# No direct scores in the fill: first keys stacked through two queues, W_proj's extra columns summed by GpSimd

### Which function is being tuned?

```python
x = x + conv(ln_c(x))                      # x: 8 x 32 x 32 x 384, so 1024 tokens of 384 per core
#   conv: q, k, v = split(x @ W_qkv); 12 heads of 32
#         attn = softmax(q k^T / sqrt(32))
#         gw = softmax(q gp^T / softplus(t)); attn *= gw gw^T
#         attn /= attn.sum(axis=queries) + 1e-8;  out = (attn v) @ W_proj
t = x + (gelu(ln_t(x) @ kron(fc_1, fc_2).T) @ kron(proj_1, proj_2).T)
```

### Which lines change?

The direct scores go; all tiles use stacked parts. Head 0's keys are stacked by SyncE and ScalarE, its queries in two halves, and head 3's stacking moves behind the fill. "m" leaves TensorE, with its two inputs' loads: GpSimd multiplies W_proj by fc's factor and sums by twelves; VectorE gives the row sum for the centring. The first group weights go through in two halves, copied out by VectorE instead of ScalarE. SIDE's entries in the fill get other steps, stack_g of head 0 comes before the log-sum rows in SyncE's order, and GpSimd's two subtractions for fc1 move into the fill's steps.

```diff
-    ("v", 0, 0, over(0, 3)), ("g", 0, 0, (4,)), ("g", 0, 1, (5,)), ("q", 1, 0, over(6, 2)),
-    ("lse", 0, 0, (8,)), ("v", 0, 1, over(8, 3)), ("q", 1, 1, over(11, 2)), ("m", 0, 0, (13,)), ("logit", 1, 0, (14,)), ("logit", 1, 1, (16,)),
+    ("v", 0, 0, over(0, 3)), ("g", 0, 0, (3,)), ("v", 0, 1, over(3, 2)), ("g", 0, 1, (5,)),
+    ("q", 1, 0, over(5, 3)), ("lse", 0, 0, (8,)), ("q", 1, 1, over(8, 5)), ("logit", 1, 0, (14,)), ("logit", 1, 1, (16,)),
...
-CENTRE_AT = 7
+CENTRE_AT, W_PART_STEPS, W_CENTRE_STEP, FC1_AT = 3, 7, 5, 9
...
+            sp.dma_start(f2_s[:, :], fc2).then_inc(wproj_in, 16)
+            sp.dma_start(wproj[:, :, 0:DIM], w_proj).then_inc(wproj_in, 16)
             sp.dma_start(wqkv[:, 1:GROUPS, :, :, :], w_qkv[:, 1:GROUPS, :, :, :]).then_inc(qkv_in, 16)
-            for dst, src in ((f2_s[:, :], fc2), (f2_blocks[:, :, :], fc2_blocks), (w_proj_t_raw, w_proj_t),
-                             (wproj[:, :, 0:DIM], w_proj), (w_last[:, 0:DIM], w_proj_last), (p1_s[:, :, :], p1),
+            for dst, src in ((w_last[:, 0:DIM], w_proj_last), (p1_s[:, :, :], p1),
                              (p2_s[:, :], p2_blocks)):
...
-            sp.wait_ge(qk0_hi, qk0_count("k", 1))
-            stack_k(0, (0, 2))
-            sp.wait_ge(qk0_lo, qk0_count("k", 1))
-            stack_k(0, (1,))
-            sp.wait_ge(qk0_hi, qk0_count("q", 1))
-            stack_q(0, (0, 1))
-            sp.wait_ge(qk0_lo, qk0_count("q", 1))
-            stack_q(0, (2,))
-            for hd in range(1, HG):
+            def stack_first_q(half, signal):
+
+                cols = slice(half * CH, (half + 1) * CH)
+                sp.wait_ge(qk0_hi, qk0_count("q", half))
+                for r, part in enumerate((q_hi, q_hi, q_lo)):
+                    if part is q_lo:
+                        sp.wait_ge(qk0_lo, qk0_count("q", half))
+                    sp.dma_start(q_st[HEAD_DIM * r:HEAD_DIM * (r + 1), 0, cols].bitcast(F32),
+                                 part[rows_of(0), cols].bitcast(F32)).then_inc(signal, 16)
+
+            def stack_both(hd):
                 stack_q(hd)
                 stack_k(hd)
+
+            stack_first_q(0, first_in)
+            sp.wait_ge(qk0_hi, qk0_count("k", 1))
+            stack((k_hi, k_lo, k_hi), k_st, rows_of(0), 0, first_in, (0,))
+            sp.wait_ge(qk0_lo, qk0_count("k", 1))
+            stack((k_hi, k_lo, k_hi), k_st, rows_of(0), 0, first_in, (1,))
+            stack_first_q(1, stacked[0])
+            for hd in (1, 2):
+                stack_both(hd)
...
-                jobs.append((max(split_step("g", g, PIECES - 1) + 1.5,
+                jobs.append((max(split_step("g", g, PIECES - 1) + (1.5 if g > 0 else 1.1),
                                   TT * (hd - G_SLOTS) + TT + LAG + 0.5), stack_g, hd))
...
-            jobs.append((side_done("m", 0, 0) + 1.3, load_last, 0))
+            jobs.append((LAG + 0.4, load_last, 0))
+            jobs.append((LAG + 0.2, stack_both, HG - 1))
...
-            rest_of_fc1(1)
-            rest_of_fc1(3)
-            pool.wait_ge(fc1_ok, 3)
...
+            def w_part(n):
+
+                if n == 0:
+                    pool.wait_ge(wproj_in, 16 * 2)
+                    pool.wait_ge(xt_mm, TT)
+                    pool.tensor_tensor(w_blocks, wproj[:, :, 0:DIM].rearrange("p k (j i) -> p k j i", i=KIN),
+                                       f2_s[:, :].unsqueeze(1).unsqueeze(1).broadcast_to([P, KC, KRON, KIN]),
+                                       ALU.mult).then_inc(w_part_step, 1)
+                    return
+                pool.wait_ge(w_part_step, n)
+                m = wproj[:, :, DIM:WIDE]
+                if n == 1:
+                    pool.tensor_tensor(w_halves, w_rows[:, :, 0:6], w_rows[:, :, 6:12], ALU.add).then_inc(w_part_step, 1)
+                elif n == 2:
+                    pool.tensor_tensor(w_thirds, w_halves[:, :, 0:3], w_halves[:, :, 3:6], ALU.add).then_inc(w_part_step, 1)
+                elif n == 3:
+                    pool.tensor_tensor(w_pair, w_thirds[:, :, 0], w_thirds[:, :, 1], ALU.add).then_inc(w_part_step, 1)
+                elif n == 4:
+                    pool.tensor_tensor(m, w_pair.rearrange("p (k j) -> p k j", k=KC),
+                                       w_thirds[:, :, 2].rearrange("p (k j) -> p k j", k=KC), ALU.add).then_inc(w_part_step, 1)
+                elif n == 5:
+                    pool.wait_ge(centred_ok, 3)
+                    pool.tensor_tensor(w_mean[:, :], w_sum[:, :], f2_mean[:, :].broadcast_to([P, KC]),
+                                       ALU.mult).then_inc(w_part_step, 1)
+                else:
+                    pool.tensor_tensor(m, m, w_mean[:, :].unsqueeze(2).broadcast_to([P, KC, KRON]),
+                                       ALU.subtract).then_inc(wide_ok, 1)
...
+                if s == 0:
+                    pool.wait_ge(g_rec, 1)
+                    weigh_g(0, slice(0, NT // 2))
+                    pool.wait_ge(g_ok, 1)
+                    rest_of_fc1(1)
+                    pool.wait_ge(fc1_ok, 2)
+                if s == CENTRE_AT + 1:
+                    for n in range(W_CENTRE_STEP, W_PART_STEPS):
+                        w_part(n)
+                if s == FC1_AT:
+                    pool.wait_ge(lse_ok, 1)
+                    rest_of_fc1(3)
+                    pool.wait_ge(fc1_ok, 3)
                 if s in GW_NORM:
                     g = GW_NORM.index(s)
-                    pool.wait_ge(g_rec, g + 1)
-                    pool.tensor_tensor(gw[:, :, 0:GP_NUM], gw[:, :, 0:GP_NUM],
-                                       grec[:, :].unsqueeze(2).broadcast_to([P, NT, GP_NUM]), ALU.mult).then_inc(g_ok, 1)
+                    pool.wait_ge(g_rec, g + 2)
...
-            take_qk0("k", 1)
-            take_qk0("q", 1)
-            take_q0_whole(1)
             act.wait_ge(t_dve, 1)
             act.activation(tpar[:, 2:3], tpar[:, 1:2], ACT.Exp).then_inc(t_exp, 1)
             act.wait_ge(t_exp, 1)
             act.activation(tpar[:, 3:4], tpar[:, 2:3], ACT.Ln, bias=1.0).then_inc(t_act, 1)
+            take_qk0("k", 1)
+            act.wait_ge(qk0_hi, qk0_count("k", 1))
+            act.dma_start(k_st[2 * HEAD_DIM:SPLIT, 0, :].bitcast(F32), k_hi[0:HEAD_DIM, :].bitcast(F32)).then_inc(first_in, 16)
+
+            def exp_g(these):
+                act.activation(gw[:, these, 0:GP_NUM], gw[:, these, 0:GP_NUM], ACT.Exp, scale=tpar[:, 6:7]).then_inc(g_exp, 1)
+
+            take_qk0("q", 1)
+            act.mul(q_src[:, CH:TOK], ps[:, qk0_bank("q", 1), :], SCALE).then_inc(q0_whole, 1)
+            act.wait_ge(logit0_ok, 1)
+            act.wait_ge(t_dve, 4)
+            exp_g(slice(0, NT // 2))
...
+                    act.wait_ge(wide_ok, 1)
+                    act.wait_ge(xt_mm, TT)
+                if j == 3:
+
                     act.wait_ge(fc1_ok, 3)
-                    act.wait_ge(xt_mm, TT)
                 if j >= RING:
...
-            direct_scores(0, 0)
             qk0("q", 4)
-            direct_scores(0, 1).then_inc(s_mm, 1)
+            pe.wait_ge(gp_in, 16)
+            pe.wait_ge(q0_whole, 1)
+            pe.wait_ge(qk0_lo, qk0_count("k", 1))
+            logits(0, 0, LOGIT_BANKS[0]).then_inc(logit0_mm, 1)
             qk0("q", 6)
-            for s in (1, 2):
-                direct_scores(s, 0)
-                direct_scores(s, 1).then_inc(s_mm, 1)
-            pe.wait_ge(gp_in, 16)
-            for part in range(NC):
-
-                pe.wait_ge(q0_whole, part + 1)
-                pe.wait_ge(qk0_lo, len(QK0) - 1 + part)
-                logits(0, part, LOGIT_BANKS[part]).then_inc(logit0_mm, 1)
...
-                if s < DIRECT:
-                    return
-                if t == 0 or s == DIRECT:
-                    pe.wait_ge(stacked[h], 6 * 16 * (g + 1))
+                if s == 0:
+                    pe.wait_ge(first_in, 6 * 16)
+                elif t == 0 or s == TT // NC:
+                    pe.wait_ge(stacked[h], stacked_by(hd))
...
+                if s == 0:
+
+                    pe.wait_ge(q0_whole, NC)
+                    logits(0, 1, LOGIT_BANKS[1]).then_inc(logit0_mm, 1)
...
+            for n in range(len(QK0) - 1):
+                rest_of_qk0(n)
+            dve.wait_ge(t_act, 1)
+            dve.scalar_tensor_tensor(tpar[:, 4:5], tpar[:, 0:1], 0.0, tpar[:, 3:4], ALU.max, ALU.add).then_inc(t_dve, 1)
+            dve.wait_ge(t_dve, 2)
+            dve.tensor_scalar(tpar[:, 5:6], tpar[:, 4:5], SCALE, None, ALU.mult).then_inc(t_dve, 1)
+            dve.wait_ge(t_dve, 3)
+            dve.reciprocal(tpar[:, 6:7], tpar[:, 5:6]).then_inc(t_dve, 1)
+            dve.wait_ge(const_ok, 1)
+            take_logits0(0)
+            dve.wait_ge(q0_whole, NC)
+            dve.tensor_tensor(q_lo[:, CH:TOK], q_src[:, CH:TOK], q_hi[:, CH:TOK].bitcast(F32),
+                              ALU.subtract).then_inc(qk0_lo, 1)
...
+                elif what == "g" and g == 0:
+                    wait_turn(dve, what, g, part)
```

(99 more changed lines are left out.)

8 lines of the change are left out of this document (removed).

### Where does the old version spend its time?

How to read it: one execution, slowest core, us unless ns; L and a number is a source line. 1 busy time by engine, 2 the same in 40 slices (tenths; PEclk the granted TensorE clock), 3 DMA queues, 4 the chain that set the end, 5 groups by cost and what they waited for, 6 DMA issues and landing times.

```text
span 339.5 us, 6274 instructions; the slowest of 8 cores (334.9 to 339.5 us)
## 1 busy us (share of the span) xinstructions
PE 323.6 (95%) x2065; PEld 213.1 (63%) x2065; DVE 269.4 (79%) x510; ACT 255.6 (75%) x396; POOL 164.4 (48%) x376
## 2 busy tenths in 40 slices
PE   8999888998999999999999989999999999999895
PEld 7878677655756566667675755666566564554662
DVE  4527975698899999989889989899998996565932
ACT  2335995587889989888887889899999996551682
POOL 5480440445574585346665635845534545542400
PEclk9999997699999999999999999999999999999999
DMA  7799725006007334350230553048022040000022
GB/s 183 197 288 261 166 66 125 1 3 139 18 2 177 73 93 111 84 121 2 68 88 1 122 127 90 24 96 186 15 62 50 3 102 11 15 2 12 1 84 103
DMA packets 14290, 28.62 MB, mean 84 GB/s; under 512 B 4370, under 2 KB 9138, under 8 KB 14130
## 3 DMA queue, kind: packets, MB, share of 16 engines
q1 hardware_dynamic: 13250, 26.92, 32.1%
q10 hardware_dynamic: 1008, 1.30, 1.4%
HBM read 6.08 MB, written 1.57 MB: 23 GB/s over the span
## 4 chain that ended last, share of the span: by engine, by line
PE 74%; DVE 11%; issue 6%; ACT 5%; SPq 1%; POOL 1%; DMA 1%; DVEq 0%; POOLq 0%; ACTq 0%
PE ps L968 12%; PE ps L949 11%; PE ps L995 11%; PE ps L930 11%; DVE neg_s L1207 5%; PE ps L869 5%; DVE attn L1226 4%; PE ps L786 3%; PE ps L877 3%; ACT neg_s L709 2%; PE ps L795 2%; PE ps L1059 2%; PE ps L1071 2%; PE ps L1085 2%; PE ps L902 1%
## 5 line engine op out<-in xcount | busy, mean ns | idle before, releaser
L1226 DVE CUSTOM_DVE_ANT_0 attn<-ps,attn 128x1024 f32<-128x1024 f32 x96 | 117.2, 1220 | 31.6 <-PE ps L968 29.6
L709 ACT ACTIVATE neg_s<-neg_s,neg_max 128x1024 f32<-128x1024 f32 x96 | 110.5, 1152 | 28.3 <-DVE neg_s L1207 25.9
L1207 DVE TENSOR_SCALAR_CACHE_REDUCE neg_s<-ps 128x1024 f32<-128x1024 f32 x96 | 116.1, 1215 | 2.2 <-PE ps L930 2.2
L698 ACT ACTIVATE attn<-ps 128x1024 f32<-128x1024 f32 x96 | 97.6, 1016 | 13.2 <-PE ps L949 12.8
L564 POOL TENSOR_TENSOR crec<-csum,minus_one 128x1 f32<-128x1 f32 x96 | 52.6, 548 | 87.3 <-DVE csum L1226 87.0
L968 PE MATMUL ps<-gb_st,ga_st 96*128 96x512 f32 x192 | 71.7, 454 | 1.4 <-DMA gb_st<-g_hi 1.0
L930 PE MATMUL ps<-k_st,q_st 96*128 96x512 f32 x186 | 64.3, 427 | 4.6 <-DVE neg_s L1207 4.5
L949 PE MATMUL ps<-q_st,k_st 98*128 98x512 f32 x192 | 63.8, 414 | 1.9 <-DVE csum L1226 1.5
L995 PE MATMUL ps<-attn,vc 128*32 128x256 f32 x768 | 52.7, 390 | 0.4 <-POOL vc L573 0.4
L930 PEld LDWEIGHTS ps<-k_st,q_st 96*128 96x128 f32 x186 | 31.1, 191 | 24.9 <-DVE neg_s L1207 20.9
L949 PEld LDWEIGHTS ps<-q_st,k_st 98*128 98x128 f32 x192 | 34.4, 192 | 17.9 <-ACT attn L698 8.5
(11 more groups left out here) (118 smaller groups left out, 342.4 us busy)
## 6 DMA issues: line engine op xcount, KB each, us to landing
k_st<-k_hi SPq DMA_DIRECT2D x24, 128.0 KB, 2.4
q_st<-q_hi SPq DMA_DIRECT2D x24, 128.0 KB, 2.3
ga_st<-g_hi SPq DMA_DIRECT2D x24, 128.0 KB, 2.3
gb_st<-g_hi SPq DMA_DIRECT2D x24, 128.0 KB, 2.3
k_st<-k_lo SPq DMA_DIRECT2D x12, 128.0 KB, 2.4
q_st<-q_lo SPq DMA_DIRECT2D x12, 128.0 KB, 2.4
ga_st<-g_lo SPq DMA_DIRECT2D x12, 128.0 KB, 2.3
gb_st<-g_lo SPq DMA_DIRECT2D x12, 128.0 KB, 2.3
```

Source lines behind the costliest of these rows:

```text
L698: act.activation(attn[:, j % RING, :], wide(st_bank(j)), ACT.Exp).then_inc(st_exp, 1)
L709: act.activation(neg_s[:, s % COPIES, :], neg_s[:, s % COPIES, :], ACT.Exp, bias=neg_max[:, s:s + 1], scale=-1.0, accum_out=row_sum[:, s:s ...
L1207: dve.tensor_scalar(neg_s[:, s % COPIES, :], wide(s_bank(s)), -1.0, 3.4e38, ALU.mult, ALU.min, accum_out=neg_max[:, s:s + 1]).then_inc(s_m ...
L1226: dve.tensor_tensor_reduce(a, wide(gg_bank(j)), a, 1.0, 1e-8, ALU.mult, ALU.add, csum[:, j:j + 1]).then_inc(a_ok, 1)
```

### How long did it take before?

| what | value |
|---|---|
| time, median of 3 (lowest to highest) | 338.79 us (338.3 to 339.05) |
| the profiled execution: its time, and its span on the slowest core (5) | 341.35 us, 339.5 us |
| spans of the eight cores | 334.9 to 339.5 us |
| busy: PE, DVE, ACT, POOL | 95%, 79%, 75%, 48% |
| chain of waits, PE's share; DVE's | 74%; 11% |
| core 5, granted clock from 55 to 60 us, from 60 to 65 us | 0.55, 0.50 (1.00 on the seven others) |
| core 5, log-sum rows issued by SyncE | 44.95 to 47.18 us |
| direct scores on the chain, core 5 from 15 to 75 us | 0.89 + 0.89 + 2.94 us |
| k_st copies landing, 10 to 60 us (median) | 3.1 us from k_hi, 2.8 us from k_lo |

### What was predicted before the run?

VectorE was taken to set the pace in the fill, before tile 0 meets its group weights. Gains of 0.8 us there and about 1.7 from the extra columns gave 338.8 - 2.5 = 336.3 us, range 333.2 to 339.4.

### Did it help?

The kernel now needs 2.2% more time.

The changed kernel takes 346.8 us (median of 4 executions, 345.07 to 347.96), beside 338.92 us before (338.3 to 340.51): a ratio of 1.0222, with a 95% interval of 1.0186 to 1.0257. It is slower. A ratio is taken against the kernel before as timed beside the run, without the few executions in which one die as a whole ran slower, so it need not be the quotient of two medians.

What follows compares the result with a forecast made beforehand.

Steps and rivals of the forecast that it cites:

- Its copy lands about 3 us later: Head of the fill: the last key split ends near 22.2 us; its copy, issued then, lands about 3 us later.
- The first maximum near 27.4: Head of the fill: VectorE's first row maximum comes near 27.4 us instead of 26.87, half a microsecond later.
- off the path: Fill: the direct scores' 4.72 us leave TensorE, but VectorE sets the pace, so that saving is mostly not gained.
- busy in the fill until 48.9 us: Fill: thirteen maxima at about 1.2 us, plus VectorE's added copies and sum, occupy VectorE until about 48.9 us.
- The log-sum rows land last, near 51: End of the fill: log-sum rows, issued after the group weights' six copies until about 49.3 us, land near 51.
- The extra columns' matmuls are worth 1.7 us: TensorE: 18 matmuls, 2.57 us on the chain of waits, go away; about 1.7 us of it should come through.
- gain 0.8 us at its end: End of the fill: tile 0 is multiplied by its group weights near 52.8 us instead of 53.58, 0.8 us gained.
- The way to a slower end: TensorE, waiting for stacked keys, drops to half clock: some 2 us lost, about 341 us; slower had chance 0.24.

### Why was the prediction wrong?

The forecast was 336.3 us, 2.5 us faster; measured were 346.8 us, 2.2% slower. The main cause: the first copies of stacked keys, which the change makes every tile wait for, shared the DMA engines with weights that were streaming, and the last of them took 5.4 to 7.5 us to land (7.4 on the slowest core) where about 3 were assumed. VectorE's first row maximum came 1.7 to 4.2 us later, core by core (28.7 to 31.2 us instead of 26.4 to 27.3). TensorE, left idle by this wait and by a second one at the end of the fill, fell to half clock behind both on all eight cores; before, five cores fell at the first place and one at the second. With the weights issued behind the copies these landed in 2.3 to 3.0 us and the time fell from 346.8 to 340.89 us. With the weights issued in two lots it was 340.64, and with unread matmuls put into the second wait as well 337.26 us, 0.85% below before (339.94 beside it).

- "Its copy lands about 3 us later": this is the step that failed. The 2.8 and 3.1 us were medians over all copies from 10 to 60 us, most of them issued when the weights had landed. The copies issued from 21 to 24 us, those that the step was about, took 6.4 to 6.6 us on the same core of before (4.2 to 7.5 over the eight cores). There the direct scores covered them: the first stacked scores were only due at 31.5 to 33.8 us.
- "The first maximum near 27.4": followed from that, and missed by 1.3 to 3.8 us. With the weights behind the copies it came at 26.6 to 27.0 on seven cores.
- The direct scores were taken to be off the path, as VectorE sets the pace: wrong in effect. Their 4.72 us gave VectorE its first tiles while the copies landed. Put back into the wait alone, they brought the first maximum back to 26.2 to 26.9 us on seven cores and the time to 343.05 us. The rest of the loss stayed, since the clock fell there as well and the second wait remained.
- VectorE was to be busy in the fill until 48.9 us. The terms given for it (thirteen maxima of 1.2 us from 27.4 on, and 2.5 us of added work) reach only 45.5; where the other 3.4 come from is not said. No term of the sum uses this figure.
- "The log-sum rows land last, near 51": the order came true, the time slipped with the start (55.05 us on the slowest core). What the step left out is that TensorE then stands idle for 2 to 3 us. With the log-sum rows issued ahead of the group weights again, as before the change, it stood idle for the group weights instead, and the time was 346.21 us.
- "The extra columns' matmuls are worth 1.7 us": 0.5 to 0.9 on most cores, as far as the rest of the kernel shows it. From tile 0's product to the end, cores at full clock take 281.0 to 281.3 us without them (two took 281.6 and 281.8), against 281.8 to 281.9 before. Other work moved there too, so the term was not measured by itself.
- The fill was forecast to gain 0.8 us at its end. With the copies in time and the clock held it gains over 2: tile 0's product came at 50.5 to 51.0 us on the five fastest such cores, against 53.1 to 55.0 before, and they span 331.9 to 332.1 us, against 334.9 and 335.2 of cores at full clock before. So there is a gain of 3 us a core in the change, which its own waits and the clock behind them took back.
- The way to a slower end was named, TensorE waiting for stacked keys and dropping to half clock, but priced at 2 us and 341 us in all. On core 4, the slowest, 9.4 us came together: 3.5 by the later first maximum, 2.2 in the fill (28.3 us instead of 26.1) and 3.7 in the rest (285.6 us instead of 281.9), by the second period at half clock. The first period mostly withholds a gain: the fill took 26.1 to 28.3 us after and 26.1 to 27.9 before, when five cores stood at 0.50 to 0.76 for part of it too, and 24.0 to 25.1 with the clock held by unread matmuls. As the slowest of eight cores is the metric, it is enough that one of them has all three.

The Trainium skill, page "DMA: Bandwidth & Descriptors", section "Issuing engines are not separate DMA queues", says that DMAs started by different engines run on the same 16 DMA engines and interleave. The trace agrees: on the slowest core the copy that the change moved to ScalarE's queue took 7.1 us, those on SyncE's 6.5 and 7.4.

The Trainium skill, page "TensorE: Matmul & The Clock Gate", section "HAM oscillation — how this bites in real kernels", tells of a matmul kernel that falls back to the lower clock whenever it waits for a DMA between short bursts. The traces agree in part: behind a wait of 4.87 us the clock averaged 0.58 from 30 to 35 us, and with matmuls put into the wait it was 1.00. But it also averaged 0.58 to 0.76 there with the direct scores put back and no wait at all.

What stays open: why of cores with the same wait (2.0 us for the log-sum rows) one kept its clock and others lost it, and why, with that wait filled by unread matmuls, four cores fell at 50 to 65 us all the same, one of them with the same matmuls and waits as a core that did not fall. The runs show that filling the wait makes the fall rarer (a mean clock of 0.995 or more on 72% of cores instead of 39%), not what triggers it. W_proj's extra columns on GpSimd alone, without the other parts, were not tried.

### What carries over to other kernels?

Take the landing time of the very copies that will be waited for, in their own stretch of the trace; a median over the kernel mixes those that share the DMA engines with a bulk load and those that have them alone. Work that looks redundant may be what covers such a landing, so before it goes, move the bulk loads behind the copies, and look at which later copies they then meet (here tile 8's scores waited 0.6 to 3.8 us for them). On many cores, a new wait of TensorE, here one of 2 to 5 us, is priced with the half clock that may follow it, on the unluckiest core.

### What did the runs show of the hardware?

With the direct scores put back into the wait for the first stacked keys, TensorE was busy for all of 25 to 35 us on every core, and its clock fell all the same, to a mean of 0.58 to 0.76 from 30 to 35 us on all eight cores. Their 18 matmuls use 32 rows of the array. With 14 unread matmuls on 128 rows in the same place instead the clock stayed at 1.00 on every core up to 55 us, though up to 1.43 us of idle time followed them. Before the change, too, five cores stood at 0.50 to 0.76 in that stretch, behind the same direct scores. What tells the two apart for the clock was not tried.
